# Causal attention in five steps with a new order on every engine, and seven key and value products of the second cross attention moved to its beginning

## The chip, the core and the metric

The kernel runs on one core of a Trainium2 chip. A core has five engines that run their own instruction lists and wait for one another by semaphores: PE (TensorE, matrix products, with PEld for its weight loads), DVE (VectorE), ACT (ScalarE), POOL (GpSimd) and SP (SyncE, which issues transfers here). The metric is the device time of one execution in microseconds. Lower is better.

## What is computed

Two decoder layers over x of 32 sequences x 128 positions x 256 features, each sublayer followed by a residual and a layer norm. The change touches the places marked:

```python
x = ln(x + recurrent(x))                    # layer 0
x = ln(x + cross_attention_0(x, ctx))
# mixture of experts: two of eight experts per token, by rank within an expert's capacity
scores = softmax(x @ wg); topv, topi = top_k(scores, 2)            # routing    <-
y = relu(disp @ w1 + b1) @ w2 + b2                                 # experts
x = ln(x + sum(gate * y[topi, pos]))                               #            <-
# layer 1, causal attention, 2 heads of 128
q, k = rope(x @ wq) * 128**-.5, rope(x @ wk) * 128**-.5            #            <-
p = softmax(q @ k.T - 1e30 * (i < j))                              #            <-
x = ln(x + (p @ (x @ wv)) @ wo)                                    #            <-
# second cross attention: its keys and values are products of the context alone
K, V = ctx @ Wk, ctx @ Wv                                          #            <-
x = ln(x + cross_attention_1(x, K, V))
x = ln(x + scale * top4_of_64_small_networks(x))
```

## The kernel before

The work is cut into 16 units of two sequences (`UNITS`, 256 positions). The program has two blocks with a barrier between. The first holds the recurrent layer and first cross attention (`a_*`), the routing (`r_*`), the key and value products for the second cross attention (`kv_*`) and the experts (`m_*`). The second holds the causal attention (`c_*`), the second cross attention (`e_*`) and the last sublayer (`d_*`). Each part has a function for every engine, and an engine runs the functions in the order in which `add` was called. Nothing reorders them: an engine's order is the order written, and every `done`, `landed` or `wait_ge` holds up all that stands behind it on that engine.

**Routing and products.** `r_vector` computes, for every token, the expert, the rank within it and the slot, in many small VectorE operations. Then it builds one-hot matrices in four parts (`R_PARTS`, L974 and L978); PE multiplies each part (`r_slot_rows`, L1001) and VectorE turns the sums into `slot_row` (L983), the table by which GpSimd gathers the experts' rows of x (L1108). In between, PE has `kv_project` of 16 units: the context of a unit, transposed and kept in `cF_d`, times `Wk` (L485) and `Wv` (L493). ScalarE copies both results to SBUF, SP stores them in `kv_d`. The slot parts stand behind the products 6, 7, 8 and 9 of this list. Last, `split_piece` divides the first expert's weights into a rounded and a remaining part, in eight pieces (L1202, L513, L1206).

**Experts.** 16 tiles of 512 slots. PE transposes the gathered rows (L1154) and has the two products of every tile (L518).

**Causal attention.** `pipelined(..., C_LAG, step)` calls `step(t)` for t = 0, 1, ...; `t.at(k)` is the unit that is k steps behind. Four steps stand beside each other. For a unit: GpSimd gathers the experts' results (L1331); VectorE mixes them (L1479) and takes statistics (L437, L446, L451), GpSimd the root (L471), VectorE applies it (L463) which gives x3. PE transposes x3 (L477), ScalarE copies that (L1425), PE makes the products for query (bank 1) and key (bank 2), both L1355, and value (L1397). VectorE rotates query and key by three operations each (L1472 to L1474), GpSimd adds the two halves (L1318), ScalarE copies the partitions that are not rotated (L1429, L1439). PE has the scores (L1375 for the mask, L1381), VectorE their maximum (L1522) and its scaling (L1529), ScalarE the exponentials with their sums (L1458), VectorE the reciprocal (L1508), ScalarE the scaling of the probabilities (L1434). PE transposes them (L1391), ScalarE copies (L1444), PE multiplies with the values (L1405), ScalarE copies (L1452), PE has the output product (L1413). VectorE adds x3 (L1516) and normalizes again (L437 to L463).

The next stage begins with VectorE clearing a buffer (L1855) and GpSimd, ScalarE (L1818) and PE (L477) on the first unit.

## Time and profile before

| | us |
|---|---|
| runs, median of 3 | 1699.34 (1694.38 to 1700.98) |
| the profiled execution | 1695.97 |
| its span in the profile | 1694.2 |
| PE busy | 1525.8 (90%) |
| VectorE busy | 1171.0 (69%) |
| ScalarE busy | 771.3 (46%) |
| GpSimd busy | 566.0 (33%) |
| mean granted clock of PE | 0.972 of full |

All durations below are from the one profiled execution, whose time is 1.8 us more than its span. "Busy" is time inside instructions; an engine that is 90% busy over the whole program can be far less so in one stage, and that is why the tables by stretches are read and not this one. The chain that ended last goes through PE for 45% of the span in this profile.

### The profile page before, as it was taken

To read this page: it belongs to the slowest core of one execution; us is meant where nothing else is said; L and a number is where in the kernel's file an instruction comes from. 1 tells how busy PE (TensorE), PEld (TensorE's weight loads), DVE (VectorE), ACT (ScalarE), POOL (GpSimd) and SP (SyncE) were. 2 spreads that over 40 slices of the span, in tenths; PEclk is the share of its full clock that TensorE was granted. 3 is DMA by queue.
4 is the path that set the end of the run, shared out by engine and by line. 5 is a ranking of instruction groups with operands and counts; after the bars stand their busy time and mean duration, and the time that the engine had idled before them with its cause. 6 is when DMAs were issued, how large, how long until landed. Compare 5 with 4: busy or idle time off the path is not lost.

```text
span 1694.2 us, 34283 instructions
## 1 busy us (share of the span) xinstructions
PE 1525.8 (90%) x12742; PEld 1357.6 (80%) x12742; DVE 1171.0 (69%) x2438; ACT 771.3 (46%) x1463; POOL 566.0 (33%) x647
## 2 busy tenths in 40 slices
PE   3888889999999999847777779999999999998997
PEld 2777777889999999836666558888878999998997
DVE  3899987565556555257888647877876777675774
ACT  5677732254445544313444434545443444443442
POOL 1666650221221111065666211211103444443443
PEclk9999999999999999969999979999999999999999
DMA  5122253413333221032222141222106545545443
GB/s 185 63 75 78 77 173 137 171 32 97 100 101 99 95 91 38 26 93 63 75 75 74 62 150 64 61 68 64 58 21 121 117 90 114 120 89 114 91 96 71
DMA packets 118837, 152.16 MB, mean 90 GB/s; under 512 B 10330, under 2 KB 103716, under 8 KB 118180
## 3 DMA queue, kind: packets, MB, share of 16 engines
q1 hardware_dynamic: 112548, 133.42, 28.4%
q0 software_dynamic: 6144, 16.79, 3.5%
q8 instruction: 94, 1.54, 0.4%
q14 instruction: 51, 0.42, 0.1%
HBM read 111.37 MB, written 38.80 MB: 89 GB/s over the span
## 4 chain that ended last, share of the span: by engine, by line
PE 45%; DVE 6%; issue 3%; ACT 2%; POOL 1%; DMA 0%; DVEq 0%; SPq 0%; POOLq 0%; ACTq 0%
PE psum L518 21%; PE psum L1713 4%; PE psum L1697 3%; PE psum L1355 3%; PE psum L1691 2%; PE psum L1674 2%; PE psum L485 2%; PE psum L493 2%; PE psum L477 2%; DVE arena_y L463 1%; DVE arena_y L1479 1%; PE psum L1381 1%; PE psum L2074 1%; PE psum L1668 1%; DVE C_st L437 1%
## 5 line engine op out<-in xcount | busy, mean ns | idle before, releaser
L2054 POOL TENSOR_TENSOR d_g_parts<-arena_w,d_g_parts 128x512 fp32r<-128x512 f32 x128 | 165.4, 1292 | 247.9 <-ACT d_g_parts L2186 247.8
L518 PE MATMUL psum<-d_v_high,d_g_parts 128*128 128x256 f32 x1024 | 204.4, 283 | 3.1 <-DVE arena_x L1846 3.0
L518 PE MATMUL psum<-d_x_parts,d_v_high 128*128 128x256 f32 x1024 | 193.8, 286 | 6.5 <-issue 4.8
L518 PE MATMUL psum<-m_w_high,m_h_parts 128*128 128x256 f32 x1024 | 188.0, 284 | 0.0
L1180 ACT ACTIVATE arena_x<-psum,b_e 128x512 f32<-128x512 f32 x128 | 88.3, 689 | 190.0 <-PE psum L518 89.2
L1108 POOL DMA_INDIRECT arena_x<-x_d,slot_row x64 | 66.4, 1037 | 313.9 <-PE psum L1154 243.2
L518 PEld LDWEIGHTS psum<-d_v_high,d_g_parts 128*128 128x128 f32 x1024 | 167.9, 191 | 3.8 <-issue 3.1
L518 PEld LDWEIGHTS psum<-d_x_parts,d_v_high 128*128 128x128 f32 x1024 | 159.0, 191 | 12.2 <-issue 6.0
L518 PE MATMUL psum<-m_xF_parts,m_w_high 128*128 128x512 f32 x512 | 160.2, 394 | 2.1 <-DVE m_xF_parts L513 2.1
L518 PEld LDWEIGHTS psum<-m_w_high,m_h_parts 128*128 128x128 f32 x1024 | 160.7, 192 | 0.0
L2194 ACT ACTIVATE arena_y<-psum 128x512 f32<-128x512 f32 x128 | 76.4, 597 | 181.8 <-PE psum L518 181.7
L2283 DVE SCALAR_TENSOR_TENSOR psum<-arena_y,psum 128x512 f32<-128x512 f32 x128 | 88.6, 692 | 95.0 <-ACT arena_y L2194 94.7
L518 PE MATMUL psum<-d_x_parts,d_vd_low 128*128 128x256 f32 x512 | 144.9, 283 | 0.0
L518 PE MATMUL psum<-d_vu_low,d_g_parts 128*128 128x256 f32 x512 | 144.9, 283 | 0.0
L518 PE MATMUL psum<-m_w_low,m_h_parts 128*128 128x256 f32 x512 | 144.8, 283 | 0.0
L513 DVE TENSOR_TENSOR m_h_parts<-arena_x,m_h_parts 128x512 fp32r<-128x512 f32 x128 | 84.7, 687 | 44.3 <-ACT m_h_parts L1184 44.3
L518 PEld LDWEIGHTS psum<-m_xF_parts,m_w_high 128*128 128x128 f32 x512 | 96.4, 191 | 21.7 <-issue 2.3
L1785 ACT ACTIVATE arena_x<-psum,arena_x 128x1024 f32<-128x1024 f32 x64 | 71.2, 1112 | 90.0 <-PE psum L1697 90.0
L518 PE MATMUL psum<-m_xF_parts,m_w_low 128*128 128x512 f32 x256 | 100.6, 393 | 0.0
L2289 DVE TENSOR_TENSOR arena_w<-psum,arena_x 128x512 f32<-128x512 f32 x128 | 88.5, 691 | 17.4 <-DMA arena_x<-wT_d 12.6
L518 PEld LDWEIGHTS psum<-d_x_parts,d_vd_low 128*128 128x128 f32 x512 | 97.3, 190 | 1.3 <-issue 1.3
L518 PEld LDWEIGHTS psum<-m_w_low,m_h_parts 128*128 128x128 f32 x512 | 98.2, 192 | 0.0
(268 smaller groups left out, 3645.8 us busy)
## 6 DMA issues: line engine op xcount, KB each, us to landing
arena_x<-wT_d SPq DMA_DIRECT2D x128, 256.0 KB, 5.4
arena_y<-in_L_ffn_w SPq DMA_DIRECT2D x16, 1024.0 KB, 8.0
x_d<-arena_x SPq DMA_DIRECT2D x32, 256.0 KB, 2.3
...
```

The source lines that it names most:

```text
L513: return nc.vector.tensor_tensor(dst, src, high.bitcast(F32), ALU.subtract)
L518: ins = nc.tensor.matmul(dst, left[a_], right[b_], start=start and k == 0, stop=stop and k == 2, skip_group_check=True)
L1108: nc.gpsimd.indirect_dma_start(out=M["x"][:, u.p, q, :], out_offset=None, in_=x2_d.rearrange("b s d -> (b s) d"), in_offset=bass.IndirectO ...
L1180: nc.scalar.activation(M["hr"][:, m % 4, :], bank(2 + m % 4), ACT.Relu, bias=b1_e[:, (u.c // 2) % 2, m:m + 1]).then_inc(m_hs, 1)
L1355: ins = nc.tensor.matmul(bank(k)[:, h * T:(h + 1) * T], w[name][:, c, h * P:(h + 1) * P], C["x3F"][:, c, :], start=(c == 0), stop=(c == NC ...
L1697: ins = nc.tensor.matmul(bank(4 + quad % 2)[:, j * S:(j + 1) * S], X["k"][rows, u.p, par, c * T + b * S:c * T + (b + 1) * S], X["q"][rows, ...
L1713: ins = nc.tensor.matmul(bank(7)[32 * quad:32 * quad + 32, (kind * NC_ + c) * S:(kind * NC_ + c + 1) * S], left, X["eT"][:, b, at:at + S], ...
L1785: nc.scalar.activation(X["eT"][:, b, half * 1024:(half + 1) * 1024].rearrange("p (q n) -> p q n", q=2), psum[:, 4:6, :], ACT.Exp, scale=HD ...
L2054: nc.gpsimd.tensor_tensor(K["gP"][:, s % 4, 1], K["g"][:, s % 2], K["gP"][:, s % 4, 0].bitcast(F32), ALU.subtract).then_inc(d_gl, 1)
L2194: nc.scalar.activation(K["th"][:, s % 2], bank(2 + s % 4).rearrange("p (k t) -> p k t", k=2), ACT.Tanh, scale=0.5).then_inc(d_th, 1)
L2283: nc.vector.scalar_tensor_tensor(z, K["th"][:, s % 2].rearrange("p k t -> p (k t)"), 1.0, z, ALU.add, ALU.mult).then_inc(d_t, 1)
L2289: nc.vector.tensor_tensor(K["g"][:, s % 2], z, K["w"][:, s // 4, 2 * (s % 4):2 * (s % 4) + 2, :] .rearrange("p k t -> p (k t)"), ALU.mult) ...
```

## The change

1. **Routing.** The sixteen operations of a one-hot part (L978) become two on the whole part, with a wait between. Four of the eight first weight pieces stand ahead of VectorE's wait for the slot sums.
2. **Products.** Only nine of the 16 key and value products (`KV_FIRST`) stay in the routing stage; the slot parts stand behind the products 5, 6, 7 and 7. The other seven are at the beginning of the second block: SP loads their contexts first, PE and ScalarE have them ahead of all causal attention, and ScalarE issues their stores.
3. **Causal attention.** Five steps in place of four. Both normalizations end on ScalarE (`ln_result`, scale and bias from GpSimd, which has a multiplication more each time); the addition of x3 is a product with the identity on PE, so that the second statistics read the bank. The query buffer is double. Every engine's order within a step is new.

The diff, its core (the order within the steps is in the rows behind it):

```diff
-                for j in range(part * n, (part + 1) * n):
-                    ins = nc.vector.tensor_scalar(R["block_id"][:, j, :], table("block"), flat["slot2"][:, j:j + 1],
-                                                  table("token")[:, j % B:j % B + 1], ALU.is_le, ALU.mult)
-                ins.then_inc(r_oh, 1)
+                then(nc.vector.tensor_tensor(R["block_id"][:, at, :],
+                                             flat["slot2"][:, at, None].broadcast_to([P, n, NB + 1]),
+                                             table("block")[:, None, :].broadcast_to([P, n, NB + 1]), ALU.is_ge))
...
+            dve.wait_ge(m_w[0], 32)
+            for j in range(M_BEFORE):
+                split_piece(dve, Unit(0, 0), 0, j)
             dve.wait_ge(r_sums, 1)
...
+        KV_FIRST = 9
...
-            for n in range(1, UNITS):
+            for n in range(1, KV_FIRST):
                 kv_project(pe, Unit(0, n, 4))
...
+        def kv_rest_tensor(pe):
+            for k in range(KV_REST):
+                pe.wait_ge(kr_in[k], 16)
+                done(pe, kr_s, Unit(0, k - 2), 2)
+                project_features(bank(4 + 2 * (k % 2)), "L1_xattn_Wk", KV["cF_rest"][:, k])
+                project_rows(bank(5 + 2 * (k % 2)), "L1_xattn_Wv", KV["cF_rest"][:, k]).then_inc(kr_p, 1)
+            pe.wait_ge(kr_s, 2 * KV_REST)
+
+        def kv_rest_scalar(act):
+            for k in range(KV_REST):
+                act.wait_ge(kr_p, k + 1)
+                landed4(act, kr_st, Unit(0, k - 4, 4))
+                for j in range(2):
+                    nc.scalar.activation(KV["kv_rest"][:, k % 4, j], bank(4 + 2 * (k % 2) + j),
+                                         ACT.Copy).then_inc(kr_s, 1)
+                act.wait_ge(kr_s, 2 * (k + 1))
+                act.dma_start(kv_d[KV_FIRST + k], KV["kv_rest"][:, k % 4]).then_inc(kr_st[k % 4], 16)
 
         def c_sync(sp):
             def step(t):
+                if t.fixed and t.n < 2:
+                    for k in ((0, 1), range(2, KV_REST))[t.n]:
+                        kv_rest_load(sp, k)
...
+        def root_and_shift(pool, u, stats, sems):
...
+            nc.gpsimd.tensor_tensor(stats[:, :, 8:9], stats[:, :, 9:10], minus_half[:, :, :], ALU.pow).then_inc(sems[2], 1)
+            pool.wait_ge(sems[2], u.n * 2 + 1)
+            nc.gpsimd.tensor_tensor(stats[:, :, 11:12], stats[:, :, 10:11], stats[:, :, 8:9],
+                                    ALU.mult).then_inc(sems[2], 1)
...
+        def ln_result(act, u, src, dst, stats, sems):
...
+            for b in range(UB):
+                ins = nc.scalar.activation(dst[:, b, :], src[:, b, :], ACT.Identity, scale=stats[:, b, 8:9],
+                                           bias=stats[:, b, 11:12])
...
+                        nc.tensor.matmul(bank(7)[:, b * D:(b + 1) * D], ident, C["x3"][:, u3.c % 4, b, :],
+                                         start=True, stop=False)
...
+                u0, u1, u2, u3, u4 = (t.at(k, UNITS) for k in (1, 2, 3, 4, 5))
...
+                if u1:
+                    done(act, c_qt, u1)
+                    done(act, c_S, u1.back(2))
+                    nc.scalar.activation(C["q"][64:P, u1.p], bank(1)[64:P, :].rearrange("p (h t) -> p h t", h=H1),
+                                         ACT.Copy).then_inc(c_q2, 1)
+                if u2:
+                    done(act, c_sub, u2)
...
+                    for n in range(UB * H1):
+                        ins = nc.scalar.activation(C["e"][:, u2.p, n, :], heads(bank(4))[:, n, :], ACT.Exp,
```

In VectorE's new step the units stand like this: second statistics (5 behind), mixing and first statistics (1), maximum and scaling (3), rotation of the query (2), reciprocal (3), rotation of the key (2).

PE in the routing stage, before: L485 and L493 are one key and value product, L1001 a slot part. These are part 1, product 8, part 2, product 9 and part 3; behind them stand the products 10 to 15 and then the experts' first transposes (L1154).

```order
L1001 MATMUL psum<-arena_x 128x65 x16
L485 MATMUL psum<-arena_y,arena_w 128x256 x4
L493 MATMUL psum<-arena_w,arena_y 128x256 x4
L1001 MATMUL psum<-arena_x 128x65 x16
L485 MATMUL psum<-arena_y,arena_w 128x256 x4
L493 MATMUL psum<-arena_w,arena_y 128x256 x4
L1001 MATMUL psum<-arena_x 128x65 x16
```

And now (L1007 is the slot part, L1166 the first transposes): part 1, product 7, parts 2 and 3 together, product 8, transposes.

```order
L1007 MATMUL psum<-arena_x 128x65 x16
L485 MATMUL psum<-arena_y,arena_w 128x256 x4
L493 MATMUL psum<-arena_w,arena_y 128x256 x4
L1007 MATMUL psum<-arena_x 128x65 x32
L485 MATMUL psum<-arena_y,arena_w 128x256 x4
L493 MATMUL psum<-arena_w,arena_y 128x256 x4
L1166 MATMUL psum<-arena_w,arena_x 128x128 x8
```

The first slot part stands one product earlier than before and the last one two, and behind the last one there is one product ahead of the transposes where there were six.

ScalarE in a full round of the causal attention, before: copy of x3 transposed, query, scaling, key, probabilities, value, output, exponentials.

```order
L1425 ACTIVATE arena_y<-psum 128x512
L1429 ACTIVATE arena_y<-psum 64x512
L1434 ACTIVATE arena_y<-arena_y 128x128 x4
L1439 ACTIVATE arena_y<-psum 64x512
L1444 ACTIVATE arena_y<-psum 128x512
L1448 ACTIVATE arena_y<-psum 128x512
L1452 ACTIVATE arena_y<-psum 128x512
L1458 ACTIVATE arena_y<-psum,arena_y 128x128 x4
```

And now: copy of x3 transposed, probabilities, second normalization (from the bank), query, exponentials, output, key, first normalization, scaling, value.

```order
L1501 ACTIVATE arena_y<-psum 128x512
L1505 ACTIVATE arena_y<-psum 128x512
L1381 ACTIVATE arena_y<-psum,C_st 128x256 x2
L1512 ACTIVATE arena_y<-psum 64x512
L1519 ACTIVATE arena_y<-psum,arena_y 128x128 x4
L1526 ACTIVATE arena_y<-psum 128x512
L1530 ACTIVATE arena_y<-psum 64x512
L1381 ACTIVATE arena_y<-arena_y,C_st 128x256 x2
L1538 ACTIVATE arena_y<-arena_y 128x128 x4
L1544 ACTIVATE arena_y<-psum 128x512
```

The query's copy now stands directly ahead of the exponentials (L1519), and the first normalization (L1381 from `arena_y`) and the scaling behind the key's copy (L1530).

PE in the same round, before: query product, mask and scores, key product, transposes of the probabilities, value product, product with the values, output product, transposes of the next x3.

```order
L1355 MATMUL psum<-arena_y,arena_w 128x256 x4
L1375 MATMUL psum<-causal_bf,ident_bf 128x512
L1381 MATMUL psum<-arena_y 128x128 x4
L1355 MATMUL psum<-arena_y,arena_w 128x256 x4
L1391 MATMUL psum<-arena_w,arena_y 128x128 x4
L1397 MATMUL psum<-arena_w,arena_y 128x256 x4
L1405 MATMUL psum<-arena_y 128x128 x4
L1413 MATMUL psum<-arena_w,arena_y 128x256 x4
L477 MATMUL psum<-arena_w,arena_y 128x128 x4
```

And now: transposes of x3 and of the probabilities, query, mask and scores, key, product with the values, value, then the identity and output products.

```order
L477 MATMUL psum<-arena_w,arena_y 128x128 x4
L1439 MATMUL psum<-arena_w,arena_y 128x128 x4
L1425 MATMUL psum<-arena_y,arena_w 128x256 x4
L1451 MATMUL psum<-causal_bf,ident_bf 128x512
L1457 MATMUL psum<-arena_y 128x128 x4
L1425 MATMUL psum<-arena_y,arena_w 128x256 x4
L1470 MATMUL psum<-arena_y 128x128 x4
L1478 MATMUL psum<-arena_w,arena_y 128x256 x4
L1485 MATMUL psum<-arena_y,arena_w 128x256
L1488 MATMUL psum<-arena_w,arena_y 128x256 x2
```

The scores (L1457) are still behind a query product (L1425), which is now that of the unit one step younger than theirs, as before; the transposes of the probabilities have moved to the front.

## Rows read from the trace of the kernel before

**Rows 1.** Busy time by stretches: start:end, length, then each engine's busy us (instructions)

```profile
core 0: us, PE busy (x) PEld busy (x) DVE busy (x) ACT busy (x) POOL busy (x), PEclk, DMA share, GB/s
749.89:963.19 213.30, 161.58 (x825) 131.85 (x824) 172.84 (x427) 90.44 (x267) 114.25 (x144) 0.95 0.24 70
265.90:337.13 71.23, 68.58 (x372) 60.40 (x373) 50.32 (x126) 18.62 (x34) 8.21 (x8) 1.00 0.49 170
```

**Rows 2.** Timeline of PE, routing: start, length, engine, line, count [idle before <-releaser]

```profile
286.56 1.89 PE L485 MATMUL psum<-arena_y,arena_w 128*128 128x256 f32 x8
...
290.01 3.68 PE L1001 MATMUL psum<-arena_x 128*128 128x65 f32 x32
...
337.13 1.09 PE L1154 MATMUL psum<-arena_w,arena_x 128*128 128x128 f32 x8 [1.18 <-ACT arena_x L1035]
340.33 1.19 PE L518 MATMUL psum<-m_xF_parts,m_w_high 128*128 128x512 f32 x2 [2.10 <-DVE m_xF_parts L513]
```

**Rows 3.** Timeline of VectorE, routing

```profile
281.87 2.29 DVE L974 TENSOR_TENSOR arena_x<-arena_x,arena_w 128x2048 f32<-128x2048 f32 x1
...
315.07 0.23 DVE L983 TENSOR_TENSOR slot_row<-arena_x 128x64 int32<-128x64 f32 x1
...
328.52 0.43 DVE L1206 CAST m_w_high<-m_piece 128x512 fp32r<-128x512 f32 x1
```

**Rows 4.** Timeline of GpSimd: the fourth gather's issue for the first tile

```profile
320.38 0.94 POOL L1108 DMA_INDIRECT arena_x<-x_d,slot_row  x1 [0.30 <-issue]
```

**Rows 5.** The second block's first transfer and products (SP, PE, ACT), and a context load's landing

```profile
721.08 0.38 SPq L1302 DMA_DIRECT2D arena_y<-x_d  x1
...
733.71 1.11 PE L477 MATMUL psum<-arena_w,arena_y 128*128 128x128 f32 x4 [18.51 <-DVE arena_y L463]
735.51 5.29 PE L1355 MATMUL psum<-arena_y,arena_w 128*128 128x256 f32 x16 [0.69 <-ACT arena_y L1425]
...
734.86 0.60 ACT L1425 ACTIVATE arena_y<-psum 128x512 f32<-128x512 f32 x1 [29.81 <-PE psum L477]
...
DMA to landing us min/median/max: 3.0/3.6/5.5
```

**Rows 6.** Timeline of VectorE, first maximum and its scaling

```profile
749.89 0.69 DVE L1522 TENSOR_REDUCE arena_y<-psum 128x4 f32<-128x512 f32 x1 [4.92 <-PE psum L1381]
750.62 0.17 DVE L1529 TENSOR_SCALAR arena_y<-arena_y 128x4 f32<-128x4 f32 x1
```

**Rows 7.** Timeline of ScalarE and VectorE: hand-overs of a late round, and a pair's price

```profile
958.40 0.67 DVE L1472 TENSOR_TENSOR arena_y<-psum,arena_w 64x512 f32<-64x512 f32 x1
...
956.28 0.59 ACT L1452 ACTIVATE arena_y<-psum 128x512 f32<-128x512 f32 x1
956.76 0.37 ACT L1458 ACTIVATE arena_y<-psum,arena_y 128x128 f32<-128x128 f32 x1
...
960.49 0.59 ACT L1439 ACTIVATE arena_y<-psum 64x512 f32<-64x512 f32 x1 [0.30 <-DVE arena_y L1474]
...
967.71 1.28 ACT L1434 ACTIVATE arena_y<-arena_y 128x128 f32<-128x128 f32 x4 [0.24 <-DVE arena_y L1508]
...
972.07 2.06 ACT L1818 ACTIVATE arena_x<-arena_x,kb_par,arena_w 128x256 f32<-128x256 f32 x4
```

**Rows 8.** Timeline of PE and VectorE: a query product and the maximum behind it

```profile
846.90 1.97 PE L1355 MATMUL psum<-arena_y,arena_w 128*128 128x256 f32 x8 [1.40 <-ACT arena_y L1429]
...
850.23 0.69 DVE L1522 TENSOR_REDUCE arena_y<-psum 128x4 f32<-128x512 f32 x1 [1.40 <-PE psum L1381]
```

**Rows 9.** PE by stretches of 6 us: length, busy, granted clock, DMA share, GB/s

```profile
862.00:868.00 6.00, 6.00 (x28) 0.75 0.14 43
```

**Rows 10.** Timeline of VectorE: last maximum, a normalization pair, first clearing of the next stage

```profile
963.19 0.69 DVE L1522 TENSOR_REDUCE arena_y<-psum 128x4 f32<-128x512 f32 x1 [0.74 <-PE psum L1381]
963.80 0.73 DVE L463 TENSOR_SCALAR arena_y<-arena_y,C_st 128x256 f32<-128x256 f32 x2
...
978.93 1.76 DVE L1855 MEMSET arena_x<- 128x2048 f32 x1 [0.38 <-issue]
```

283 lines of the change are left out of this document (152 added, 131 removed).

## The prediction

> **What bounds the kernel now.** I read the windows table first, by stretches, because the change touches three of them: the routing stage (265.9 to 337.1 us), the start of the causal attention stage, and its rounds. In the routing stretch the row says who is full: PE is busy 68.6 of 71.2 us, everybody else is not [rows 1]. So there a product taken out of PE's list is worth its own time, as long as what follows it is not waiting for somebody else. In the attention stretch no engine is full: DVE 172.8, PE 161.6, POOL 114.3 and ACT 90.4 of 213.3 us [rows 1]. That stretch runs from the first score maximum (L1522) to the sixteenth, so it holds 15 rounds of 14.22 us on average. With nobody full, the length of a round is a loop through several engines, and only a walk through the queues gives it. Between the two lies the expert stage, where PE works without a pause from 340.33 [rows 2] on; it moves as a block, and I charge it nothing.
>
> **Part 1, routing: what leaves PE.** Before, PE's list is product 5, 6, part 0 of the slot sums, 7, part 1, 8, part 2, 9, part 3, then 10 to 15, then the first transposes of the experts. One product (L485 and L493) fills 3.45 us: it begins at 286.56 and the slot part behind it at 290.01 [rows 2]; a slot part fills 3.5. Afterwards, counted from the end of product 5 at 286.56, come part 0, product 6, part 1, product 7, parts 2 and 3, product 8. The last slot part is behind two products fewer, so the sums come 6.9 us earlier and the slot rows, at 315.07 before [rows 3], at 308.2.
> Does VectorE keep up? Its four parts begin at 281.87 with 2.29 us for 2048 elements each [rows 3]. The sixteen small operations behind that become two on 1040 elements: 1.16 each by the same rate per element, up to 1.25 if a fixed share weighs more; with 1.25 a part is 4.7 and four end at 300.6. Then come four of the eight weight pieces, which before fill the time from the slot rows to 328.95, 1.7 each [rows 3]: 307.4, just ahead of the sums at 307.8. The other four follow until 315.3, covered by the gathers. If that cover fails, VectorE is late by its excess, up to 2 us.
> The gathers: their fourth issue starts 5.3 us behind the slot rows and takes 0.94 [rows 3, 4]; with 2.8 us to land this gives 317.2 for the data. PE is free from 311.1, so the transposes (L1154) stand at 317.2 where they stood at 337.13, and the first expert product at 320.4 in place of 340.33 [rows 2]. **Term 1: -19.9 us.** PE idles six microseconds there, but it begins the experts slowly before as well (1.19 us for the first two recorded products of 512 columns [rows 2]), so I add nothing, and keep +-2 for it.
>
> **Part 2, the seven products come back.** The block starts at 721.08 [rows 5]. Now the loads of the context chunks are first on SP's queue; such a load lands in 3.6 us, 5.5 at worst [rows 5]. PE starts at 724.8 and needs 7 x 3.45 = 24.2 us, and it starts cold: in the trace the products of the first round take 5.29 us for two sets of eight, 1.7 over the full rate [rows 5]; with the earlier start I take 2.7. That gives 751.7. Before, PE is idle here until 733.71 [rows 5], so the first nine of these 27 us are free. The rest is not, because of a queue: ScalarE has the fourteen copies and seven DMA issues ahead of its first normalization, and only that gives x3 to PE. Two copies and an issue after the last product (0.6, 0.5 and 0.5) end at 753.3, the normalization of two halves takes 1.1, PE's transposes start at 754.5. VectorE's mixing of unit 1 waits there too (it overwrites the buffer that ScalarE reads), and so do GpSimd's root and the gathers behind it.
> From those transposes to the first maximum it took 16.2 us before. Now: transposes and copy 1.35, query product 2.0, two rotations 4.2, copy 0.6, normalization of unit 1 1.0, transposes and copy 1.45, query product and scores 3.33 [rows 6 to 8], 13.95 in all; the first maximum is at 768.5 against 749.89. **Term 2: +18.6 us**, between +17 and +23 (the upper end if PE stands at its lower clock level in the first round too, or loads land as late as the 5.5).
>
> **Part 3, the round.** In the new order I follow what each engine has to finish before the next thing, from maximum to maximum. VectorE: maximum and scaling, 0.73, then 0.11 until the next operation starts [rows 6]. Rotation of the next unit's query, three operations, until ScalarE's copy starts: 2.09 [rows 7]. ScalarE's list holds this copy **ahead** of the exponentials, so these wait for it though their maximum is ready 2 us earlier: 0.62. Exponentials until the key's rotation, with VectorE's reciprocal between, 1.64; rotation until ScalarE's copy 2.09 [rows 7]. Copy 0.62, then the normalization of x3, which is new on this engine: four operations of the same kind (scale and bias as vectors, 128x256 from SBUF, L1818) take 2.06, so two cost 0.98 [rows 7]. Scaling of the probabilities 1.19 out of 1.28 [rows 7], value copy 0.48 (a copy starts 0.48 before its follower [rows 7]), copy of x3 transposed until the query product 0.65 [rows 5], query product and scores until the maximum 3.33 (846.90 to 850.23 [rows 8]), because PE has the scores **behind** the next unit's query product.
> Sum 0.84 + 2.09 + 0.62 + 1.64 + 2.09 + 0.62 + 0.98 + 1.19 + 0.48 + 0.65 + 3.33 = **14.53 us**. Everything else fits beside it: the two added identity products (0.86) stand where PE waits, the second loop (3.6 until the exponentials, these 1.4, output copy 0.6, output product 2.7, statistics 1.3, mixing 1.9, statistics 1.3) closes in 12.8 us and has 1.7 in reserve. GpSimd, busy 7.6 us a round [rows 1] with issue gaps between its gathers, gets two small multiplications more; its second root is ready some 3 us behind the maximum, and ScalarE wants it at 7.9. VectorE's 11.5 us of a round [rows 1] fall to about 8.5, and that buys nothing while the loop stands.
> Bounds: with 0.74 for the normalization pair and 0.48 after both half-height copies it is 14.0; with every hand-over 0.03 longer 14.9. I take 14.53, the middle row by row. The last round is 11.0, as it has no next query and no x3: 14 x 14.53 + 11.0 = 214.4. Before, three of the 15 rounds took 1.5 to 1.7 us more, and in these the query product runs at the 1.2 GHz level: the window of one of them has a granted clock of 0.75 [rows 9]. PE's quiet stretch before the query product is as long in the new order and a little fuller, so I give the new kernel one such round, 1.6. Together 216.0 against 213.3: **Term 3: +2.7 us**, between -6 and +9.
> On ScalarE: Activation LUTs, section Rules for kernel authors, the Trainium skill would have additions and multiplications stay on VectorE and not go to ScalarE. The trace agrees with it on the price of a pair: 0.73 on VectorE when nothing disturbs it [rows 10] against 0.98; by 0.73 the loop would be 14.28 and the kernel 3.5 us shorter.
>
> **Part 4, the end of the stage.** From the last maximum to VectorE's first clearing for the next stage (L1855) 15.74 us pass [rows 10]. Now: exponentials, output copy 14, product with identity 2.6, transposes 0.5 and copy 0.6 of unit 15, the second normalization of unit 14 on ScalarE (1.1, ahead of unit 15's output copy), output copy, product, statistics: 14.5, since the last scaling is ScalarE's. **Term 4: -1.2 us**, +-1.
>
> **Sum** against the profiled execution (1695.97 us, span 1694.2): -19.9 + 18.6 + 2.7 - 1.2 = +0.2, 1696.2. The median of the runs is 3.4 above the profiled one, so I predict 1699.5. A measurement of this kernel can tell about 0.5% (8.5 us) from no change.
>
> **Rivals.**
> *The round follows the fullest engine* (faster). For it: VectorE is the fullest and loses 3 us a round, and the maximum waits only 1.4 us for PE [rows 8]. Then the round would be PE's own work, 10.8 us now [rows 1] and 0.9 for the identity products, and 14 x 2.8 = 39 us would go: 1660. Against it: ScalarE's and PE's lists close the loop above whatever VectorE does. Chance 0.10. The Trainium skill (Perfetto Trace Analysis, Identifying the Most-Contended Engine) says to optimize the engine of highest occupancy first, which is this rival.
> *PE falls to the lower clock in most rounds* (slower). PE would have a quiet stretch from 8.3 to 11.2 us of each round with 0.9 of work in it, and another of 1.2 before the output product. Each round in which the query product runs at 1.2 GHz costs 1.6. From seven such rounds it decides; at eight the kernel is 11 us slower, 1710. Chance 0.13.
> *The seven products cost more than their time* (slower). If a product waits for its load or for ScalarE's copies and issues, 5 us each in place of 3.45, the start of the stage loses another 11 us: 1710. ScalarE has some 2 us of work for each, the loads are issued 0.4 apart; so 0.07.
>
> **How the numbers follow.** My forecast has 0.70. Its own range, from the bounds above (they will not all fall on one side), is -8 to +9, 1691.5 to 1708.5; about a tenth of it lies past 0.5% on either side. Faster by over 0.5%: 0.10 + 0.08 = 0.18. Slower: 0.13 + 0.05 + 0.05 = 0.23. Same: 0.59. With most of both slower rivals just past its end, the range is 1691 to 1710.
>
> **What would show it.** First expert transposes near 317 and the expert products near 320: term 1. Seven products from 725 - 20 to 752 - 20 and ScalarE's first normalization right behind the last issue: term 2. In the rounds, the exponentials start 0.6 after the half-height copy of the query and never before, and maxima stand 14.5 apart: term 3; if they stand 13.5 or less apart, the loop is broken somewhere and the forecast is too slow. VectorE should idle before the maximum, waiting for PE, in every round. I am wrong if ScalarE is found ahead of the rotations, if GpSimd's sums come after 8.5 us of the round, or if the experts start later than 323.

## The result, and the profile after

The changed kernel takes 1706.69 us in the median (11 runs, 1697.75 to 1716.21), the kernel before 1698.11 (11 runs, 1692.77 to 1700.98). The ratio is 1.0057, with a 95% interval of 1.0037 to 1.0076: slower, by a little more than the half per cent that I had called no change. The forecast was 1699.5, range 1691 to 1710: the time lies inside the range, 7.2 us above the forecast. The two profiled executions differ by 10.6 us: span 1704.8 after, 1694.2 before.

The page of the changed kernel says first what it did not do. Its head, busy time by engine:

```profile
span 1704.8 us, 34482 instructions
PE 1540.4 (90%) x12806; PEld 1366.7 (80%) x12806; DVE 1135.3 (67%) x2334; ACT 799.1 (47%) x1527; POOL 577.2 (34%) x679
```

VectorE was relieved of 35.7 us over the whole program (1171.0 before) and of 104 instructions. None of that arrived in the time. To see where the 10.6 us came from I put the same events of both traces side by side:

| event | before | after | difference | step |
|---|---|---|---|---|
| experts' first product | 340.33 | 322.14 | -18.2 | routing -18.2 |
| first maximum, causal attention | 749.89 | 751.38 | +1.5 | products +19.7 |
| last maximum | 963.19 | 966.15 | +3.0 | rounds +1.5 |
| first clearing, second cross attention | 978.93 | 982.31 | +3.4 | end of stage +0.4 |
| last stage's first product | 1271.1 | 1275.9 | +4.8 | second cross attention +1.4 |
| last stage's last product | 1678.5 | 1689.0 | +10.5 | **last stage +5.7** |

More than half of the loss stands in a stage whose code is unchanged and which the prediction charged nothing. Later, "last stage" with a number means this distance from its first to its last product.

PE in the routing stage of the changed kernel, behind its ninth product (timeline: start, length, engine, line; what answers to [rows 2]):

```profile
318.10 1.94 PE L1166 MATMUL psum<-arena_w,arena_x 128*128 128x128 f32 x8 [5.49 <-DMA arena_x<-x_d,slot_row]
322.14 1.19 PE L518 MATMUL psum<-m_xF_parts,m_w_high 128*128 128x512 f32 x2 [2.10 <-DVE m_xF_parts L513]
```

VectorE there: the wait for the slot sums is the last one, as forecast (answers to [rows 3]):

```profile
309.14 0.23 DVE L988 COPY arena_x<-psum 128x65 f32<-128x65 f32 x1 [1.14 <-PE psum L1007]
309.40 0.23 DVE L989 TENSOR_TENSOR slot_row<-arena_x 128x64 int32<-128x64 f32 x1
```

The second block's start on PE, and under it VectorE's first maximum (these answer to [rows 5, 6]):

```profile
705.31 3.78 PE L485 MATMUL psum<-arena_x,arena_w 128*128 128x256 f32 x8 [8.68 <-DMA arena_x<-cF_d]
...
729.95 1.89 PE L493 MATMUL psum<-arena_w,arena_x 128*128 128x256 f32 x8
734.60 0.63 PE L477 MATMUL psum<-arena_w,arena_y 128*128 128x128 f32 x4 [2.76 <-ACT arena_y L1381]
735.91 5.41 PE L1425 MATMUL psum<-arena_y,arena_w 128*128 128x256 f32 x16 [0.69 <-ACT arena_y L1501]
...
746.57 3.28 PE L1425 MATMUL psum<-arena_y,arena_w 128*128 128x256 f32 x8 [0.69 <-ACT arena_y L1501]
```

```profile
751.38 0.69 DVE L1587 TENSOR_REDUCE arena_y<-psum 128x4 f32<-128x512 f32 x1 [2.92 <-PE psum L1457]
```

One full round of the attention, ScalarE (795.52 to 810.01 from maximum to maximum on VectorE). The half-height query copy L1512 waits for VectorE's rotation (L1557), and only behind it come the exponentials L1519:

```profile
798.46 0.59 ACT L1512 ACTIVATE arena_y<-psum 64x512 f32<-64x512 f32 x1 [4.73 <-DVE arena_y L1557]
799.08 0.37 ACT L1519 ACTIVATE arena_y<-psum,arena_y 128x128 f32<-128x128 f32 x1
...
802.83 0.59 ACT L1530 ACTIVATE arena_y<-psum 64x512 f32<-64x512 f32 x1 [1.76 <-DVE arena_y L1557]
803.45 1.09 ACT L1381 ACTIVATE arena_y<-arena_y,C_st 128x256 f32<-128x256 f32 x2
804.45 1.26 ACT L1538 ACTIVATE arena_y<-arena_y 128x128 f32<-128x128 f32 x4
```

```profile
795.52 0.69 DVE L1587 TENSOR_REDUCE arena_y<-psum 128x4 f32<-128x512 f32 x1 [1.57 <-PE psum L1457]
...
810.01 0.69 DVE L1587 TENSOR_REDUCE arena_y<-psum 128x4 f32<-128x512 f32 x1 [1.56 <-PE psum L1457]
```

**The last stage.** Here the reader should look at two things. First the windows, start:end, length, then each engine's busy us, of the kernel before and then of the changed one. Before, PE is full in the second of them; after, it isn't, although the granted clock is 1.00:

```profile
1390.00:1450.00 60.00, 60.00 (x487) 57.33 (x486) 41.23 (x94) 26.93 (x53) 25.81 (x22) 1.00 0.49 106
1450.00:1510.00 60.00, 60.00 (x490) 57.89 (x489) 42.52 (x102) 26.32 (x53) 25.77 (x21) 1.00 0.59 121
```

```profile
1390.00:1450.00 60.00, 59.56 (x485) 57.35 (x484) 46.13 (x100) 25.56 (x50) 25.15 (x21) 1.00 0.44 91
1450.00:1510.00 60.00, 57.49 (x456) 53.94 (x454) 45.12 (x96) 26.09 (x52) 26.29 (x23) 1.00 0.46 97
```

Second, what VectorE waits for. Groups of VectorE's instructions from 1280 to 1690, busy us and mean ns, then idle time and what ended it. Before:

```profile
L2289 DVE TENSOR_TENSOR arena_w<-psum,arena_x 128x512 f32<-128x512 f32 x127 | 87.8, 691 | 13.6 <-DMA arena_x<-wT_d 8.8 <-POOL d_g_parts L2054 0.4 <-DVE psum L2283 0.4
L2255 DVE TENSOR_TENSOR arena_w<-arena_w 128x128 f32<-128x128 f32 x15 | 4.4, 292 | 0.5
L2265 DVE TENSOR_SCALAR arena_w<-arena_w,scale_b 128x2 f32<-128x2 f32 x15 | 3.9, 257 | 0.5
```

After, the same three lines of code:

```profile
L2364 DVE TENSOR_TENSOR arena_w<-psum,arena_x 128x512 f32<-128x512 f32 x127 | 87.7, 691 | 45.8 <-DMA arena_x<-wT_d 41.3 <-POOL d_g_parts L2129 0.4 <-DVE psum L2358 0.2
L2330 DVE TENSOR_TENSOR arena_w<-arena_w 128x128 f32<-128x128 f32 x15 | 15.3, 1022 | 0.5
L2340 DVE TENSOR_SCALAR arena_w<-arena_w,scale_b 128x2 f32<-128x2 f32 x15 | 14.6, 976 | 0.5
```

The wait for the loads of the gate weights (`wT_d`) went from 8.8 to 41.3 us in this stretch (from 12.6 to 41.3 over the whole stage), and two routing instructions that were 0.29 and 0.26 us long in the mean became 1.02 and 0.98. One occurrence, VectorE's timeline, and GpSimd's beside it:

```profile
1469.16 1.26 DVE L2330 TENSOR_TENSOR arena_w<-arena_w 128x128 f32<-128x128 f32 x1
...
1472.51 1.31 DVE L2340 TENSOR_SCALAR arena_w<-arena_w,scale_b 128x2 f32<-128x2 f32 x1
```

```profile
1468.88 1.39 POOL L2129 TENSOR_TENSOR d_g_parts<-arena_w,d_g_parts 128x512 fp32r<-128x512 f32 x1 [1.24 <-ACT d_g_parts L2261]
1472.50 1.29 POOL L2129 TENSOR_TENSOR d_g_parts<-arena_w,d_g_parts 128x512 fp32r<-128x512 f32 x1 [2.23 <-ACT d_g_parts L2261]
```

VectorE's instruction starts just behind GpSimd's and ends 0.15 and 0.03 us after it (1470.42 to 1470.27; 1473.82 to 1473.79). The second one works on two elements per partition and still takes 1.31 us: that is waiting inside an instruction, and no row calls it a wait. In between, the instructions with one input or the output in PSUM (L2358, L2364) keep their 0.69 whatever GpSimd does. So does L2318, a reduction with its one input and its output in SBUF: it runs from 1466.53 to 1466.82 in the middle of a subtraction (1466.23 to 1467.64) and takes its usual 0.29. Not every instruction on SBUF alone is held.

### The profile page after: what moved, and what is told of

Read it like the earlier page. It is cut to its first block, busy times and chain, and to the rows that moved or that the text cites. A ratio compares the mean times of both kernels' runs of the same rounds, so it can differ in the third digit from the quotient of the medians.

```text
span 1704.8 us, 34482 instructions
## 1 busy us (share of the span) xinstructions
PE 1540.4 (90%) x12806; PEld 1366.7 (80%) x12806; DVE 1135.3 (67%) x2334; ACT 799.1 (47%) x1527; POOL 577.2 (34%) x679
## 4 chain that ended last, share of the span: by engine, by line
PE 26%; DVE 12%; issue 8%; DMA 6%; ACT 5%; SPq 1%; POOL 1%; DVEq 0%; ACTq 0%; POOLq 0%
DMA arena_x<-wT_d 5%; PE psum L1788 4%; PE psum L518 3%; PE psum L1772 3%; PE psum L485 3%; PE psum L493 2%; PE psum L1766 2%; PE psum L1425 2%; DVE psum L2358 2%; PE psum L1749 2%; DMA wT_d<-arena_w 1%; DVE arena_y L1557 1%; ACT arena_y L1519 1%; DVE arena_y L1556 1%; ACT arena_y L1538 1%
## 5 line engine op out<-in xcount | busy, mean ns | idle before, releaser
L2261 ACT ACTIVATE d_g_parts<-arena_w 128x512 fp32r<-128x512 f32 x128 | 80.7, 631 | 142.0 <-DVE arena_w L2364 142.0
L2358 DVE SCALAR_TENSOR_TENSOR psum<-arena_y,psum 128x512 f32<-128x512 f32 x128 | 88.1, 688 | 59.7 <-ACT arena_y L2269 59.6
L2364 DVE TENSOR_TENSOR arena_w<-psum,arena_x 128x512 f32<-128x512 f32 x128 | 88.4, 691 | 45.8 <-DMA arena_x<-wT_d 41.3
```

The costliest lines, as they stand in the source:

```text
L2261: nc.scalar.activation(K["gP"][:, s % 4, 0], K["g"][:, s % 2], ACT.Copy).then_inc(d_gh, 1)
L2358: nc.vector.scalar_tensor_tensor(z, K["th"][:, s % 2].rearrange("p k t -> p (k t)"), 1.0, z, ALU.add, ALU.mult).then_inc(d_t, 1)
L2364: nc.vector.tensor_tensor(K["g"][:, s % 2], z, K["w"][:, s // 4, 2 * (s % 4):2 * (s % 4) + 2, :] .rearrange("p k t -> p (k t)"), ALU.mult) ...
```

## The experiments

Two questions: is a round the loop that I added up, or does something else set it; and where do the 5.7 us of the last stage come from. At first I had two suspects of the change itself for the second, ScalarE's stores and the new order. All ratios are to runs of the kernel before on the same chip; its median was 1697.6 to 1698.2 in all three sets of runs, so the medians of different experiments can be set side by side. Every kernel has one trace (the kernel before has two), and a length read from it is that of one execution.

**1. The stores by SP.** The seven stores of keys and values are issued by SP in the attention's second step in place of ScalarE.

```diff
-                act.wait_ge(kr_s, 2 * (k + 1))
-                act.dma_start(kv_d[KV_FIRST + k], KV["kv_rest"][:, k % 4]).then_inc(kr_st[k % 4], 16)
...
+                if t.fixed and t.n == 1:
+                    for k in range(KV_REST):
+                        sp.wait_ge(kr_s, 2 * (k + 1))
+                        sp.dma_start(kv_d[KV_FIRST + k], KV["kv_rest"][:, k % 4]).then_inc(kr_st[k % 4], 16)
```

> The changed kernel, but SP issues the seven key and value stores at the start of the second block in place of ScalarE. The changed kernel lost 10.6 us of span, of which 3.4 us stand before the second cross attention, 1.3 in its first two units and 5.7 in the last stage, whose code is the same: there VectorE waits 41.3 us for the loads of wT_d instead of 12.6. Theory Q (the second hardware queue that ScalarE opens slows the later loads): the median landing of these loads goes from 6.3 back to about 5.4 us, VectorE's wait for them back to 10 to 15 us, the last stage to about 413 us from its first product to the end of the span less 5, and the kernel is 4 to 6 us faster than the changed one. Theory V (the last stage varies by itself from execution to execution): no such return; its length in this profile can be anything between that of before and that of after, and the kernel is within 3 us of the changed one. In both, the rounds of the causal attention stay 14.5 us apart and the first maximum comes 0.5 to 1.5 us earlier, since seven issues leave ScalarE's list.

1712.52 us, ratio 1.0081 (1.0052 to 1.0110), no gain. The first maximum came at 750.26, 1.1 earlier. The last stage took 412.4 against 413.1, with 43.6 us of wait for the loads: ScalarE's queue is not what made it long. But the rounds now alternated between 14.48 and 16.2 us. Windows: the second half of a short round, then the two halves of the long one behind it (796.36 to 812.54):

```profile
789.10:796.36 7.26, 5.75 (x33) 4.44 (x32) 4.19 (x19) 5.33 (x12) 5.15 (x8) 1.00 0.12 35
796.36:804.40 8.04, 6.66 (x35) 5.67 (x34) 5.00 (x9) 3.29 (x12) 4.74 (x7) 1.00 0.33 100
804.40:812.54 8.14, 6.62 (x29) 4.82 (x28) 4.14 (x19) 4.64 (x11) 5.55 (x10) 0.79 0.30 89
```

And the query product at the end of a long round (781.88) and of the short one behind it (796.36), a row of PE's timeline each:

```profile
777.05 3.62 PE L1427 MATMUL psum<-arena_y,arena_w 128*128 128x256 f32 x8 [0.45 <-ACT arena_y L1503]
...
793.22 1.99 PE L1427 MATMUL psum<-arena_y,arena_w 128*128 128x256 f32 x8 [0.45 <-ACT arena_y L1503]
```

3.62 against 1.99, and a granted clock of 0.79 in the second half of a long round against 1.00: this is my rival of the lower clock, at 1.7 a round, in seven of the fifteen rounds; between the first and the last maximum lie 226.9 us, 12.1 more than in the changed kernel. Neither theory had this. In the profiled execution of the changed kernel it did not happen: behind its first round the maxima are 14.48 to 14.60 apart.

**2. The products alone.** The kernel before with parts 1 and 2 of the change, and the old attention in four steps.

```diff
+        KV_FIRST = 9
...
+        def kv_rest_tensor(pe):
...
+        def kv_rest_scalar(act):
```

> The kernel before with the change of the routing stage and the seven products at the start of the second block, but the old order of the causal attention (four steps). Theory of the sum: the first expert products at about 322 (18 us earlier than before), the first maximum 18 to 21 us later after the end of the experts, so that it stands at 748 to 752, and rounds as before (13.9, with three or so at 15.5). Total against before: 0 to +3 us. Rival (the products cost more than their time at the start): first maximum at 755 or later and the kernel 5 us or more slower than before. What the last stage does here tells whether its 5.7 us come with the moved products (theory Q) or not: with them +6 more, so +6 to +9 in all.

1695.74 us, ratio 0.9984 (0.9968 to 1.0001): at most a trifle faster. The experts began at 321.60. The first maximum came at 744.56, 5.3 before that of the kernel before, so that from the experts' first product to the first maximum 13.4 more are lost here and 19.7 in the changed kernel. I had expected 18 to 21. The difference shows in these rows:

```profile
732.09 0.66 PE L477 MATMUL psum<-arena_w,arena_y 128*128 128x128 f32 x4 [1.18 <-ACT arena_x L1333]
733.43 3.72 PE L1404 MATMUL psum<-arena_y,arena_w 128*128 128x256 f32 x16 [0.69 <-ACT arena_y L1476]
```

With the normalization still on VectorE, PE waits 1.18 for ScalarE, not 2.76, and two sets of products take 3.72, not 5.41; the window 727 to 744 has a granted clock of 1.00, and 734 to 747 in the changed kernel 0.87. By the last maximum the kernel is 8.8 ahead of the kernel before, but then it gives 5.0 back before the second cross attention begins (20.75 from the last maximum to the first clearing, for 15.74): the granted clock is 0.50 from 956 to 975, and an output product takes 3.78 where it took 1.99. The last stage took 413.1 with 33.0 of wait, in a kernel that does not have the new order. So the new order is not needed to make it long.

**3. The order alone.** The changed kernel with all sixteen products in the routing stage.

```diff
-        KV_FIRST = 9
+        KV_FIRST = UNITS
```

> The changed kernel with all sixteen products left in the routing stage, so the five steps and the new order alone (with the routing stage's two small edits). Theory of the loop: maxima 14.5 us apart in every round, the last 11.0, with the first maximum at 745 to 752 (nothing ahead of ScalarE's first normalization); the experts begin within 1 us of where they did before. Total against before: 0 to +4 us. Rival (the lighter VectorE pays, and the moved products ate the gain): rounds of 12 us or less and 25 us or more faster than before. If the last stage is again some 5 us longer than before though ScalarE opens no queue, theory Q is wrong.

1709.14 us, ratio 1.0083 (1.0052 to 1.0113). Experts at 341.07, first maximum 751.98, rounds 15.06 and then 14.49 (two of 14.61), the last one 11.07. The rounds behind the first are those of the changed kernel to 0.1, as expected. The time is not: I had expected 0 to +4 and the span grew by 11.7, of which 6.5 are the last stage: 413.9, with 44.9 of wait. Either of the two parts, the seven products or the new order, comes with the long last stage. What experiments 2 and 3 share is the change of the routing stage, which no experiment left out; whether that has a part in it was not tried.

**4. The exponentials ahead of the query copy.** One block of ScalarE's list in the changed kernel moved behind the exponentials and the output copy.

```diff
-                if u1:
-                    done(act, c_qt, u1)
-                    done(act, c_S, u1.back(2))
-                    nc.scalar.activation(C["q"][64:P, u1.p], bank(1)[64:P, :].rearrange("p (h t) -> p h t", h=H1),
-                                         ACT.Copy).then_inc(c_q2, 1)
...
+                if u1:
+                    done(act, c_qt, u1)
+                    done(act, c_S, u1.back(2))
+                    nc.scalar.activation(C["q"][64:P, u1.p], bank(1)[64:P, :].rearrange("p (h t) -> p h t", h=H1),
+                                         ACT.Copy).then_inc(c_q2, 1)
```

> The changed kernel with one block moved in ScalarE's list: the half-height copy of the query now stands behind the exponentials and the output copy instead of ahead of them. No instruction is added or removed. Theory of the loop (maximum, query rotation, copy, exponentials, key rotation, copy, normalization, scaling, value copy, copy of x3, query product, scores): the exponentials run beside the query's rotation, and the loop loses the copy 0.62 and the exponentials 1.54, less 0.04: rounds of 12.4 us (12.2 to 12.8), 14 x 2.1 = 29 us faster than the changed kernel, about 20 us faster than before (0.988). Rival (the round is set by the amount of work, or by GpSimd or the second loop through the output product): rounds stay at 14.0 or more, within 7 us of the changed kernel.

1660.27 us, ratio 0.9779 (0.9757 to 0.9802). VectorE's maxima, two of sixteen:

```profile
790.28 0.69 DVE L1587 TENSOR_REDUCE arena_y<-psum 128x4 f32<-128x512 f32 x1 [0.98 <-PE psum L1457]
802.58 0.69 DVE L1587 TENSOR_REDUCE arena_y<-psum 128x4 f32<-128x512 f32 x1 [0.99 <-PE psum L1457]
```

12.30 in place of 14.49: 2.2 us a round, 31.9 over sixteen maxima (182.9 against 214.8), for an instruction of 0.6 us in another place. The rival had rounds of 14.0 or more. That is the strongest evidence for the loop: the copy held the exponentials for the rotation of a unit that nobody was waiting for. No engine's list has lost an instruction. The 31.9 are not the whole gain, and the kernel came out about 17 us faster than I had expected: the traces lie 44.8 apart. Of the rest, 8.4 are the last stage (404.7, with 20.5 of wait for the loads) and 5.4 the second cross attention (288.2 from its first clearing to the last stage's first product, for 293.6), whose first 40 us had a granted clock of 0.83 in place of 0.70 (0.9 go the other way elsewhere). The moved copy touches neither stage.

**5. Scores ahead of the query product.** As 4, and on PE the next unit's query product (`project(u1, 1, ...)`) stands behind the scores, right ahead of the key product.

```diff
-                if u1:
-                    done(pe, c_x3F, u1)
-                    project(u1, 1, "L1_attn_wq", c_q, (c_qt, c_q2))
...
+                if u1:
+                    done(pe, c_x3F, u1)
+                    project(u1, 1, "L1_attn_wq", c_q, (c_qt, c_q2))
                 if u1:
                     project(u1, 2, "L1_attn_wk", c_k, (c_kt, c_k2))
```

> The changed kernel with the last experiment's order of ScalarE (exponentials ahead of the query copy), and on TensorE the scores of unit u moved ahead of the query product of unit u+1. Theory (a round is one loop through the hand-overs, here: maximum and scaling 0.84, exponentials and reciprocal 1.64, key rotation 2.09, key copy 0.62, LN3 pair 0.98, probability scaling 1.19, value copy 0.48, x3F copy 0.65, and the 3.33 between the x3F copy and the end of the scores, of which the query product is 1.3 to 1.9): rounds fall from the 12.29 of the last experiment to 10.4 to 11.2, the first maximum stays near 750 to 752, the last near 911 to 920, time about 1640 (1630 to 1648). Rival one (the engines' own work takes the loop's place: VectorE is busy 9.1 to 9.3 of a round of 14.5, TensorE 11.6): rounds no shorter than 11.6, time 1650 or more. Rival two (a lower granted clock in the rounds, as in the first experiment's every second round of 16.2): rounds alternate, 1.7 apart. Rival three: the query product now ends too late for the rotation, rounds stay at 12.3.

1648.86 us, ratio 0.9725 (0.9704 to 0.9746). Sixteen maxima in 170.0, another 12.9 less, and the first one at 747.56, 4.1 earlier. The ten rounds in the middle alternate between 10.7 to 11.1 and 12.0 to 12.2, 11.5 in the mean: above my 10.4 to 11.2, and the time just above my bound of 1648. Three of the maxima, and the window of the round between the first two (start:end, length, then PE, PEld, VectorE, ScalarE and GpSimd busy, PE's clock):

```profile
805.25 0.68 DVE L1587 TENSOR_REDUCE arena_y<-psum 128x4 f32<-128x512 f32 x1
817.32 0.69 DVE L1587 TENSOR_REDUCE arena_y<-psum 128x4 f32<-128x512 f32 x1
828.33 0.68 DVE L1587 TENSOR_REDUCE arena_y<-psum 128x4 f32<-128x512 f32 x1
...
805.25:817.32 12.07, 11.78 (x67) 10.42 (x66) 9.11 (x30) 8.14 (x22) 9.10 (x14) 1.00 0.29 92
```

No bracket behind them: VectorE no longer waits for PE's scores, these wait for VectorE. The loop that I had added up is open. What bounds the round now is near PE's own work, my rival one: PE is busy 11.78 of 12.07 us in this round, 10.13 of 11.01 in the next and 160.1 of 170.0 over all. VectorE still waits 2.27 for PE's output product ahead of its statistics. Which hand-over makes every second round longer was not tried.

**6. Eleven products in routing.** As 5, with `KV_FIRST = 11`.

> The same, with eleven of the sixteen key and value products in the routing stage and five at the second block's start, in place of nine and seven. Theory (TensorE idles between its ninth product and the transposes that wait for the gather's landing, 5.49 before the transposes in the trace of the changed kernel, and two products need about 5.6 to 6.9): the experts' first product stays at 321 to 324 (at 322.1 with nine), and the first maximum of the second block comes two products earlier than 751.6, at 745 to 747; time 4 to 8 below the run beside it. Rival (the products are not hidden, 3.45 each in front of the transposes): the experts' first product at 327 to 329 and the time the same as the run beside it.

1650.78 us, ratio 0.9708 (0.9674 to 0.9742). PE in the routing stage:

```profile
316.80 1.89 PE L493 MATMUL psum<-arena_w,arena_y 128*128 128x256 f32 x8
319.87 1.09 PE L1166 MATMUL psum<-arena_w,arena_x 128*128 128x128 f32 x8 [1.18 <-ACT arena_x L1047]
323.77 1.19 PE L518 MATMUL psum<-m_xF_parts,m_w_high 128*128 128x512 f32 x2 [2.81 <-DVE m_xF_parts L513]
```

Two products of 6.9 us delay the experts by 1.75, and the first maximum comes at 742.93, 4.6 earlier than in 5. They were hidden for the most part, as expected, and the transposes take 1.09 and not 1.94, behind a wait of 1.18 and not 5.49. Yet the time did not go down: in the traces the 5.7 gained by the last maximum are lost in the second cross attention, 293.4 for 288.0 (granted clock 0.70 for 0.83 in its first 40 us), and the last stage took 414.2 where it had taken 405.5, with 45.4 of wait where it had 22.0. The two traces exaggerate this: that of 5 is the fastest of its four executions, that of 6 the slowest. The medians are 1.9 apart.

**7. The gate weights' transpose a slice earlier.** The last stage works in eight slices a round. In the changed kernel PE's transpose of the gate weights and ScalarE's copy, from which SP's stores and loads start, are moved from slice 5 to slice 4.

```diff
-                    if s == 5 and u1:
+                    if s == 4 and u1:
                         d_weights_turn(pe, u1)
...
-                    if s == 5 and u1:
+                    if s == 4 and u1:
                         d_take_weights(act, u1)
```

> The changed kernel, with one step of the last stage earlier: TensorE's transpose of the gate weights and ScalarE's copy of it stand in slice 4 of a round of eight slices, not in slice 5, so that the stores and loads through device memory start about 3 earlier. In the traces so far the last stage (from its first to its last product) took 407.4 in the kernel before, 404.7 with the exponentials first, and 412.4 to 413.9 in the other four; those four have VectorE waiting 33 to 45 for these loads (12.6 and 20.5 in the two short ones), and two of VectorE's routing instructions stretched from 0.29 and 0.23 to about 1.27 and 1.31, until GpSimd's subtraction beside them ends. Theory L (the stretch makes the loads late, and their lateness costs the time): VectorE's wait for the loads falls under 12, the last stage takes 402 to 408, time 1697 to 1702. Theory V (the stretch costs VectorE's own time, about 2 a round, and so the time): the wait falls, but the last stage stays at 411 to 414 and the time at 1705 to 1708. Theory N (neither, the length is set at the stage's entry or by the program's place in memory): both stay.

1697.89 us, ratio 1.0009 (0.9995 to 1.0023): 8.8 less than the changed kernel. Up to the last stage the trace is the same (last maximum 966.10, first product 1275.6); the last stage took 405.4 in place of 413.1. PE's second window is full again (so is the first):

```profile
1450.00:1510.00 60.00, 60.00 (x485) 57.13 (x484) 40.19 (x90) 26.43 (x53) 25.76 (x22) 1.00 0.53 117
```

VectorE's wait for the loads, over the whole stage, and an unstretched L2340:

```profile
L2364 DVE TENSOR_TENSOR arena_w<-psum,arena_x 128x512 f32<-128x512 f32 x128 | 88.5, 692 | 24.3 <-DMA arena_x<-wT_d 19.1 <-DVE psum L2358 1.0 <-POOL d_g_parts L2129 0.2
...
1467.37 0.23 DVE L2340 TENSOR_SCALAR arena_w<-arena_w,scale_b 128x2 f32<-128x2 f32 x1
```

19.1 is more than my "under 12", but the length and the time are theory L's. Theory V is not refuted by that: it took the stretch to stay, and most of it went. All ten executions lie at or under 1701.7, where only one of eleven of the changed kernel does. The edit left the stretch in only four rounds of fifteen, where the changed kernel has eleven: seven rounds in the middle, 184.7 us long together there, take 177.0 here without it. The stretch and the wait went together, so this doesn't say how much of the loss is either by itself. In the last four rounds both stayed: stretched, 2.4 to 2.6 of wait each but 4.25 in the last (2.8 to 3.0 and 4.20 in the changed kernel), and at most 0.1 shorter than there.

**8. The kernel before once more**, unchanged.

> The kernel before, unchanged, for a second profile of it. If the last stage's length is tied to the kernel, it again takes 406 to 409 from its first to its last product, with VectorE's routing instructions at 0.29 and 0.23 (one of them, the scan, near 0.63 to 0.73) and under 20 of wait for the loads. If it is a matter of chance between executions, it can show 412 to 414 with two instructions stretched to 1.27 and 1.31, and then the 5.7 that the changed kernel lost in its last stage is not the change's.

1699.14 us; last stage 409.3, wait 15.2. Two rounds in the middle (26.4 and 25.7) have L2255 at 1.26, all others at 0.29. So the kernel before can slip into the stretched state too, for two rounds; it did not stay there.

**9. All edits together**: 4, 5, 6 and 7 on the changed kernel.

> The changed kernel with all four later edits together: ScalarE's exponentials ahead of its query copy, TensorE's scores ahead of the query product, eleven products in the routing stage, and the gate weights' transpose and copy in slice 4 of the last stage. The kernel without the last of these took 1650.8, with a last stage of 414.2 (first to last product), VectorE 45.4 in wait for the loads of the gate weights, and its times lay 12.7 apart. Theory L (late loads set the last stage's length, and an earlier transpose takes them off the path): last stage 403 to 407, VectorE's wait under 22, all else as in that kernel (experts' first product 323.8, first maximum 743, last 912), time 1640 to 1646, spread under 8. Rival (the last stage's length goes by when and how it is entered, and the earlier transpose helped the changed kernel by chance): last stage 411 to 415, time 1648 to 1653.

1645.98 us, ratio 0.9683 (0.9666 to 0.9699). Experts 323.59, first maximum 741.62, last 911.56, last stage 406.1 with 17.8 of wait; the four times lie 4.8 apart, against 12.7 in experiment 6. The length of 7 came back in another kernel, whose last stage begins 52 us earlier. Its time is at the upper end of what I expected, and the interval overlaps that of experiment 6, so the 4.8 between the medians rest on the trace more than on the times. This is the best version: 52 us under the kernel before.

**10. The kernel before with the earlier transpose**, the edit of 7 alone.

> The kernel before with only the gate weights' transpose and copy in slice 4 of the last stage. Its last stage took 407.4 and, in a second profile, 409.3, with VectorE waiting 12.6 and 15.2 for the loads. Theory L: the wait falls and the last stage takes 404 to 408, time 1694 to 1697.5, 0 to 4 under the kernel before (the gain is small because the kernel before was mostly in the short state already). If the earlier transpose brings 7 in every kernel, whatever the state of its last stage, time 1689 to 1692, and then the changed kernel's loss in the last stage isn't what the edit took away.

1697.59 us, ratio 0.9990 (0.9978 to 1.0002), wait 9.0, last stage 409.0. Behind the first two its rounds are 25.1 to 25.4, but for one in the middle, and all of L2255 at 0.29. In a kernel whose loads come nearly in time the edit brings nothing that can be measured. The one round in the middle takes 32.2, where the changed kernel's has 29.2. In the kernel before, that round (32.0) has PE idle without a named releaser and a granted clock of 0.83:

```profile
1530.37 0.61 PE L518 MATMUL psum<-d_x_parts,d_v_high 128*128 128x256 f32 x2 [3.60 <-issue]
...
1530.00:1540.00 10.00, 8.47 (x57) 8.39 (x58) 4.05 (x12) 1.92 (x4) 0.87 (x1) 0.83 0.52 106
```

It lies where the repeated part of the stage gives way to the written-out rounds at the end. So the changed kernel's last stage lost 5.7 + 2.8, some 8.5 us, in its other rounds, and had 2.8 of it back at this place. Why the place costs it less was not tried.

The last stage over all traces (from first to last product; the two routing instructions' means together; VectorE's wait for the loads):

| kernel | last stage | two means, us | wait |
|---|---|---|---|
| before / again / 10 | 407.4 / 409.3 / 409.0 | 0.55 / 0.80 / 0.55 | 12.6 / 15.2 / 9.0 |
| 4 / 5 / 7 / 9 | 404.7 / 405.5 / 405.4 / 406.1 | 1.06 / 1.06 / 1.06 / 1.06 | 20.5 / 22.0 / 19.1 / 17.8 |
| 2 | 413.1 | 1.52 | 33.0 |
| after / 1 / 3 / 6 | 413.1 / 412.4 / 413.9 / 414.2 | 1.91 / 2.16 / 2.15 / 2.15 | 41.3 / 43.6 / 44.9 / 45.4 |

Stretch, wait and length go together. Taken from one start of the last routing instruction of part 1 (L2330, L2255 before) to the next, rounds without stretch are mostly 25.1 to 25.4 us long (24.8 to 26.0 in the kernel before, leaving out the first two and the one in the middle), while the changed kernel has seven stretched ones in a row (25.9, 26.5, 25.3, 27.1, 27.1, 25.7, 27.1) and four more at the end. How it hangs together, as far as the traces go: the routing steps of unit u+1 on VectorE fall beside GpSimd's subtraction for unit u, stretch by about 2 us a round, and their result goes through PE, ScalarE, SP and two trips through device memory back to VectorE; it arrives late, VectorE holds its next slice for it (4.01 before one L2364 in this trace), ScalarE, GpSimd and PE follow, and in the next round the same instructions meet again. Experiment 7 shows that an earlier start of this chain gives the time back in the changed kernel, and 9 agrees; in the kernel before it gives nothing. That the lateness and not the stretch costs the time, and that the meeting keeps itself up, is my reading of the rows. What sets whether a kernel falls into it stays open. It is not the time of entry alone: 5 enters at 1222.7 and is short, 6 at 1222.4 and is long. Nor is it the change alone, as 4 and 5 are short without the edit of 7.

## Why the prediction was right, and where it was not

The time fell into the range, but only part of that is merit. Of the 10.4 us by which the profiled execution missed the sum (+10.6 for +0.2), the four terms missed 3.2 together (+1.7, +1.1, -1.2 and +1.6), and 7.1 stand in stages that had no term. The upper part of the range came from the bounds of the terms and from the two slower rivals, not from these stages; that it covered them is luck.

**Term 1, -19.9, measured -18.2.** The mechanism holds: PE's nine products, VectorE in time with its four weight pieces, the gathers, 5.49 us idle. The slot rows came at 309.40, not 308.2: PE began the slot parts a little over 1 us late (287.69 where I had 286.56). And the transposes took 1.94 for 1.09 [rows 2], with a granted clock of 0.60 from 315 to 325; I had added nothing for a cold start because the first expert products are slow before as well; those stayed at 1.19, but the transposes ahead of them did not stay at 1.09. In experiment 6, with two more products in that pause, they did (1.09).

**Term 2, +18.6, measured +19.7.** The transposes came at 734.60; the prediction, 754.5 - 19.9, is the same number. Behind them I gave 14.0 to the first maximum and it took 16.8. I had priced both query products at full speed. They took 5.41 for two sets (3.72 in experiment 2) and 3.28 for one, where an undisturbed one takes 1.97 [rows 8]: PE waits 2.76 for ScalarE's copies and normalization, and the granted clock is 0.87 from 734 to 747. The step that was mis-sized is the clock in the first round, which I had kept as the upper end of the range.

**Term 3, +2.7, measured +1.5.** The loop of 14.53 was 14.49 us, thirteen times with two of 14.60 among them, and the last round 11.05 for 11.0. The extra round at the lower clock was not there; the first round had 0.7 more instead, with its query product at 2.71 for 1.99. Hand-overs of the walk stand in the rows above: query copy to exponentials 0.62, key copy to normalization 0.62, normalization to scaling 1.00 for 0.98. Experiments 4 and 5 then broke the loop at the two places which it names (copy ahead of the exponentials, query product ahead of the scores), and the round fell to 12.3 and 11.5.

**Term 4, -1.2, measured +0.4.** I let the end run through unit 15's output copy, took the product with the identity and the output product at 2.6, and the second normalization of unit 14 into it at 1.1. ScalarE does wait for GpSimd's root before that normalization:

```profile
976.11 1.02 ACT L1381 ACTIVATE arena_y<-psum,C_st 128x256 f32<-128x256 f32 x2 [1.42 <-POOL C_st L1374]
977.02 0.59 ACT L1526 ACTIVATE arena_y<-psum 128x512 f32<-128x512 f32 x1
```

But this wait lies beside PE's product with the values (974.73 to 975.89), which the copy needs anyway, so that the normalization holds the copy back by the 1.1 that I had given it. The missing 1.6 us stand on PE, in the identity (L1485) and output (L1488) products of unit 14, against those of unit 15 behind them:

```profile
969.22 1.19 PE L1485 MATMUL psum<-arena_y,arena_w 128*128 128x256 f32 x2 [2.21 <-ACT arena_y L1526]
970.20 1.91 PE L1488 MATMUL psum<-arena_w,arena_y 128*128 128x256 f32 x4
...
977.76 0.67 PE L1485 MATMUL psum<-arena_y,arena_w 128*128 128x256 f32 x2 [1.86 <-ACT arena_y L1526]
978.26 1.03 PE L1488 MATMUL psum<-arena_w,arena_y 128*128 128x256 f32 x4
```

The transposes behind the first set start at 973.45, 4.23 after it for my 2.6, with a granted clock of 0.62 from 969.2 to 973.4. In the trace of experiment 7 the same set takes 2.67, and the next one is slow instead. The term that was mis-sized is again the clock.

**Charged nothing: +7.1.** Of the second cross attention's +1.4 all is in its first 40 us, where PE's busy time went from 31.1 to 32.4 with the granted clock at 0.75 before and 0.70 after. In the other 253 us the difference is 0.01. The last stage's +5.7 is the failed step of this prediction. The sum has four terms and none for the stages behind the attention: they were taken, without a word, as blocks that move as a whole, as I had said of the expert stage. What the runs show in its place: the last stage, with the same code, took 404.7 to 409.3 in seven of the traces and 412.4 to 414.2 in five, with 9.0 to 22.0 or 33.0 to 45.4 of wait for its own loads. Which of the two a kernel gets stays open.

**The rivals.** *The round follows the fullest engine*: fell. VectorE is busy 131.0 us between the first and the last maximum, where it was 172.8 [rows 1], and the rounds did not shorten; they did when nobody's list got shorter. The Trainium skill's rule to optimize the engine of highest occupancy first (Perfetto Trace Analysis, Identifying the Most-Contended Engine) points at VectorE in the kernel before. This case does not bear it out: the 41.8 us taken off VectorE brought nothing, and the 31.9 of experiment 4 and the 12.9 of experiment 5 took no work from anybody. Only with the loop open, in experiment 5, is the round close to the work of the fullest engine, PE. *PE at its lower clock in most rounds*: not in the profiled execution, but experiment 1 had exactly this, seven rounds and 1.7 each, in a kernel that differs in who issues seven stores. The chance of 0.13 was not too high, and the two executions of the changed kernel at 1716 may be of that kind: their granted clock over the whole program is 0.968 and 0.967, where the other nine have 0.972 to 0.975 and the traced one of experiment 1 has 0.966. No trace shows one of them. *Seven products at 5 us*: fell. From 705.31 to 731.84 they took 26.5, 24.2 and a cold start.
